# Turned rows copied by ScalarE, normalizations in another order, padding transfers among the loads of tiles, in the last expert layer

### What does the change do?

Three edits, all in `tail`:

1. `take_x` goes from VectorE to ScalarE. There it is an activation of the kind Copy, and stands in front of the gelu of the tile two before: `take_x(0)` and `take_x(1)` after the exponentials of group 2, then for each tile i first `take_x(i + 2)` and then the four gelu activations.
2. The H normalization of all eight tiles is on ScalarE; VectorE's four are gone, and so is VectorE's wait before them. `expand(1)` waits for the eighth of ScalarE's. The four N normalizations of ScalarE stand in front of the gelu of tile 5, no longer behind it.
3. SP loads tiles 9 to 12, waits for `pads_placed`, and then issues two padding transfers, the load of tile 13, two padding transfers, tile 14, and so on to tile 16. The wait for the landing of all padding stands behind that.

The whole diff:

```diff
--- before.py
+++ after.py
@@ -1713,8 +1713,14 @@
 
             @block.scalar
             def _(act):
+                def take_x(i):
+                    act.wait_ge(turned, i + 1)
+                    act.activation(xt[i % XT][:], turn[:, 0:P], ACT.Copy).then_inc(xt_made, 1)
+
                 def gelu(first, end):
                     for i in range(first, end):
+                        if i + 2 < USED:
+                            take_x(i + 2)
                         act.wait_ge(up_made, i + 1)
                         for c in range(FC):
                             made = act.activation(hidden[i % 2][:, c, :], up[i % 2][:, c * P:(c + 1) * P], ACT.Gelu,
@@ -1722,10 +1728,13 @@
                         made.then_inc(h_made, 1)
 
                 K.take_exps(act, 2)
+                take_x(0)
+                take_x(1)
                 gelu(0, 1)
-                H.normalize_act(act, range(4))
-                gelu(1, 6)
+                H.normalize_act(act, range(GT))
+                gelu(1, 5)
                 N.normalize_act(act, range(4, GT))
+                gelu(5, 6)
                 for half in range(2):
                     act.wait_ge(transposed, half + 1)
                     act.activation(T.xt[:, part(half), :], halves[0][:].rearrange("p (j t) -> p j t", t=P), ACT.Copy).then_inc(xt_taken, 1)
@@ -1742,10 +1751,6 @@
                 def table_of(n, first=0, end=TABLE_OPS):
                     for op in range(first, min(end, LAST_TABLE_OPS) if n == 2 else end):
                         K.table(dve, n, op)
-
-                def take_x(i):
-                    dve.wait_ge(turned, i + 1)
-                    dve.tensor_copy(xt[i % XT][:], turn[:, 0:P]).then_inc(xt_made, 1)
 
                 def take_weights(i):
                     e = dve.value_load(T.tile_expert[0:1, i:i + 1], min_val=0, max_val=E - 1)
@@ -1766,8 +1771,6 @@
                     for i in range(first, end):
                         if i >= 2:
                             give_out(i - 2)
-                        if i + 2 < USED:
-                            take_x(i + 2)
                         if EARLY <= i + 2 < USED:
                             take_weights(i + 2)
 
@@ -1779,10 +1782,7 @@
                     H.take_stats(dve, half)
 
                 def expand(half):
-                    if half == 0:
-                        dve.wait_ge(H.act_normed, 4)
-                    else:
-                        dve.wait_ge(H.dve_normed, 4)
+                    dve.wait_ge(H.act_normed, 4 * half + 4)
                     xn, x = T.xn[:, part(half), :], T.x[:, part(half), :]
                     dve.tensor_tensor(xn, xn, spread(T.rows[:, 1, :], [[0, 4], [1, D]]), ALU.mult).then_inc(x_scaled, 1)
                     dve.wait_ge(x_scaled, half + 1)
@@ -1796,12 +1796,8 @@
                 add(0)
                 add(1)
                 rank(2, 0, 5)
-                take_x(0)
-                take_x(1)
                 H.root(dve)
                 steps(0, 1)
-                dve.wait_ge(H.chain, H.ROOT_OPS)
-                H.normalize_dve(dve, range(4, GT))
                 rank(2, 5, RANK_OPS)
                 steps(1, 2)
                 expand(0)
@@ -1869,11 +1865,13 @@
                 load(*SETS[0])
                 sp.wait_ge(K.chain, TABLED[1])
                 sp.wait_ge(T.scattered[1], 16 * GT)
-                load(*SETS[1])
+                load(SETS[1][0], EARLY - 4)
                 sp.wait_ge(pads_placed, 1)
                 for e in range(E):
                     at = sp.value_load(K.pad_row[0:1, e:e + 1], min_val=e * RANKS * P, max_val=e * RANKS * P + TOK)
                     sp.dma_start(T.region[bass.ds(at, P), :], T.pad[:]).then_inc(T.padded, 16)
+                    if e % 2:
+                        load(EARLY - 4 + e // 2, EARLY - 3 + e // 2)
                 sp.wait_ge(T.padded, 16 * (SPARE + E))
                 sp.wait_ge(T.scattered[2], 16 * GT)
                 sp.wait_ge(K.chain, TABLED[2])
```

### What did one profiled run look like?

The page is one execution under the profiler, slowest core; times in us unless marked ns, Lnnn a source line. Parts: engine busy times, 40 slices in busy tenths (PEclk is TensorE's granted clock), DMA queues, the critical chain, the costliest instruction groups (busy, mean ns, idle before and its releaser), DMA issues. The chain is left out here.

```text
span 735.7 us, 17389 instructions
## 1 busy us (share of the span) xinstructions
PE 663.7 (90%) x5645; PEld 502.8 (68%) x5645; DVE 604.5 (82%) x2832; ACT 281.2 (38%) x962; POOL 279.7 (38%) x330
## 2 busy tenths in 40 slices
PE   8767999479999999999999999999999996775996
PEld 7657999455666666666667666566666556765995
DVE  6685777137999999999999999999989996952673
ACT  2414656332341114353435543431433322443553
POOL 1037553383432064253263244331223510645454
PEclk9767999787999999999999999999969776798899
DMA  9802222310000010000010000000000003565330
GB/s 280 221 12 55 77 71 62 90 40 1 1 2 1 1 30 2 1 3 1 1 31 2 1 2 26 20 17 1 1 1 17 30 16 126 171 195 178 94 98 20
DMA packets 37880, 36.79 MB, mean 50 GB/s; under 512 B 5821, under 2 KB 31905, under 8 KB 37792
## 3 DMA queue, kind: packets, MB, share of 16 engines
q1 hardware_dynamic: 32256, 24.66, 11.6%
q0 software_dynamic: 5056, 10.99, 5.3%
q10 hardware_dynamic: 480, 0.04, 0.1%
HBM read 17.10 MB, written 13.42 MB: 41 GB/s over the span
## 5 line engine op out<-in xcount | busy, mean ns | idle before, releaser
L1529 DVE CUSTOM_DVE_ANT_0 sc_state<-sc_scaled,bank 128x128 f32<-128x128 f32 x1024 | 247.0, 283 | 17.8 <-PE bank L1147 16.8
L1521 DVE TENSOR_TENSOR sc_scaled<-sc_state,bank 128x128 f32<-128x128 f32 x1024 | 244.6, 280 | 0.0
L1147 PE MATMUL bank<-sc_xd,sc_wb 32*128 32x256 f32 x1024 | 188.4, 422 | 5.7 <-DVE sc_state L1529 5.4
L1147 PEld LDWEIGHTS bank<-sc_xd,sc_wb 32*128 32x128 f32 x1024 | 113.1, 193 | 72.5 <-issue 45.8
L1162 PE MATMUL bank<-sc_state,sc_cm 128*32 128x128 f32 x2048 | 86.4, 289 | 3.0 <-DVE sc_state L1529 3.0
L1145 PE MATMUL bank<-in_t,ident 128*128 128x256 f32 x256 | 85.2, 416 | 1.5 <-issue 0.8
L1162 PEld LDWEIGHTS bank<-sc_state,sc_cm 128*32 128x32 f32 x2048 | 50.1, 112 | 47.8 <-DVE sc_scaled L1521 20.5
L1397 POOL TENSOR_TENSOR xt<-sc_yc,z 128x256 f32<-128x256 f32 x15 | 10.8, 723 | 157.3 <-ACT sc_yc L1263 157.3
L1720 ACT ACTIVATE ta_hidden<-bank,ta_weights 128x128 f32<-128x128 f32 x156 | 44.5, 368 | 53.7 <-PE bank L1659 53.7
L807 ACT ACTIVATE e_hidden<-bank,e_weights 128x128 f32<-128x128 f32 x156 | 44.5, 368 | 35.1 <-PE bank L773 35.1
L1145 PEld LDWEIGHTS bank<-in_t,ident 128*128 128x128 f32 x256 | 44.8, 202 | 13.4 <-issue 5.6
(11 more groups left out here) (312 smaller groups left out, 995.3 us busy)
## 6 DMA issues: line engine op xcount, KB each, us to landing
ta_weights<-tables SPq DMA_DIRECT2D x17, 322.0 KB, 2.6
ta_rows<-region SPq DMA_DIRECT2D x39, 129.0 KB, 2.1
ffn_out<-e_outs SPq DMA_DIRECT2D x39, 64.0 KB, 1.5
row<-L_attn_x SPq DMA_DIRECT2D x4, 512.0 KB, 6.3
tables<-L_ffn_W SPq DMA_DIRECT2D x1, 2048.0 KB, 8.5
tables<-L_ffn_W SPq DMA_DIRECT2D x8, 256.0 KB, 7.5
tokens<-row SPq DMA_DIRECT2D x4, 512.0 KB, 6.2
region<-pad SPq DMA_DIRECT2D x15, 129.0 KB, 2.8
```

What stands on the lines that cost most here:

```text
L1147: last = pe.matmul(u_bank[pair % 4][:, h * 256:(h + 1) * 256], wb[rows, m, h, a, :], xd[rows, m, :, :].rearrange("p i d -> p (i d)"), star ...
L1521: dve.tensor_tensor(scaled[:, h, :], state[:, old, h, :], decay[:, h, :], ALU.mult).then_inc(steps, 1)
L1529: dve._custom_dve(ADD_CLIP, out=state[:, new, h, :], in0=scaled[:, h, :], in1=u_bank[pair % 4][:, at:at + D], s0=10.0, s1=-10.0).then_inc( ...
```

### What were the times without the change?

| | |
|---|---|
| median of three runs | 738.49 us |
| the profiled execution | 737.4 us |
| its span | 735.7 us |
| PE busy | 663.7 us (90%) |
| VectorE busy | 604.5 us (82%) |
| ScalarE busy | 281.2 us (38%) |
| POOL busy | 279.7 us (38%) |
| rows of a tile, issue to landing | 2.1 us (39 transfers) |
| weights of a tile, issue to landing | 2.6 us (17 transfers) |
| padding, issue to landing | 2.8 us (15 transfers; 7 of them earlier) |

### What happened to the run time?

The edit saved 0.72% of the run time.

Twenty runs of each: the median is 735.98 us (730.12 to 742.06) against 739.59 us (736.17 to 748.32) before. The ratio is 0.9928, with a 95% interval of 0.9905 to 0.995; that is 5.3 us of 739.59. (The ratio is taken over undisturbed executions alone, so it is not the quotient of the medians; the profiles of the runs with filled waits, with six paddings and the first with four are of disturbed executions.) The profiled execution has a span of 729.3 us for 735.7 us.

A forecast was written before the change was run, and what follows sets the result against it. Bound by VectorE's small operations, then SP's queue, then TensorE from 679.12 us. Stage 15 as if begun at 675.8 (672.7 + 1.9 + 1.2) against 682.0: 6.1 us less, 731.3 profiled, median 732.4, range 730.0 to 736.5.

The forecast's parts named there:

- VectorE's chain: VectorE's small operations up to table 1: fewer copies and normalizations make table 1 ready at 641.1 us, 2.1 earlier.
- N normalization and ranking: ScalarE's N normalizations follow the root at once: last group's scores near 642.6 us, `pads_placed` about 650.6 for 653.66.
- SP: SP's queue: padding starts at 651.5 us, paddings and four loads last 19.2, tile 17's rows leave at 671.5 for 677.06.
- a handing over: Before SP's padding: 0.7 us added, since SP and `pads_placed` were expected to arrive together, at 650.8 and about 650.6.
- The three gains named (table, stall, landing): Tile 17's rows on SP: 2.1 us from the table, 2.2 from the stall before tile 14, some 2 from padding's landing.
- Stage 14: TensorE's stage 14 begins when tile 16's weights land, 2.6 us behind their issue, at 672.7 us.
- the rival with late loads: Loads late behind padding: tile 16 takes 4.7 us to land, clock low, gain 2.3 us, 736.2; chance 0.12.
- The clock in stage 14: TensorE, waiting between tiles 12 to 16, loses 1.2 us to the low clock, with 0 and 2.9 as ends.
- the rival with the high clock: TensorE's clock stays high, no loss in stage 14: gain 7.3 us, 731.2; chance 0.12.
- ScalarE's cover: Even stretch: the 0.28 us copy fits ScalarE's 0.77 us idle time per tile, idle near 0.5 remains, no cost.
- The slower rival: TensorE at half clock in stages 3 to 7 makes the ranking 6 us later: loss 1.6 us, 740.1; chance 0.08.

The follow-up runs named there:

- filled waits: Changed kernel with eight unused products behind each of stages 11, 12 and 13: ratio to before 0.9889, layer 118.9 us.
- six paddings: Changed kernel with six of the eight paddings issued by ScalarE and two by SP: ratio to before 0.9812, layer 112.6 us.
- the first with four: Changed kernel with four of the eight paddings issued by ScalarE, first run: ratio to before 0.9779, layer 112.7 us.
- the block again: Changed kernel with all eight paddings in one block between the loads of tiles 12 and 13, second run: ratio to before 0.9865, layer 119.9 us.

### Why was the prediction right, and where its terms were off?

The forecast was 6.1 us less, 732.4 for 738.49. Measured are 5.3 less by the ratio, which would make 733.2 of 738.49; the median of the changed kernel, 735.98, lies within the range but near its upper end, and that of before was 739.59 this time. The profiled execution was forecast at 731.3 us and took 730.99, which is closer than the terms are: the layer gained 7.5 us and not 6.1, and the code ahead of it took 1.07 us longer. That part of the agreement is luck.

The times below are in the frame of before, 1.07 us off those of the changed profile.

- *VectorE's chain*: table 1 forecast at 641.1, measured 640.7. Right.
- *N normalization and ranking*: scores forecast at 642.6, measured 642.6; `pad_row` 650.6, measured 649.9. Right, but the reason is broader than the text has it: undone alone, the normalizations delay the scores by 1.4 us and table 1 by only 0.3, the copies by 2.8 and 1.5.
- *SP*: padding from 651.5, measured 650.4. I had added 0.7 us for a handing over that did not take place: `pad_row` was there half a microsecond before SP, so table 1 and four loads set the start. In three other runs (the changed kernel again, the block again, the filled waits) SP did wait for `pad_row`, 0.6 to 2.2 us. From the first padding to tile 17's rows 20.0 forecast, 20.9 measured, so that they leave at 671.3 for 671.5. The three gains named (table, stall, landing) are each seen: undoing SP's order brings the stall and the landing back.
- *Stage 14*: forecast at 672.7, measured 672.4; the weights of tile 16 landed 2.50 us behind their issue, for 2.6, so the rival with late loads did not come.
- *The clock in stage 14* is the term that was mis-sized: 1.2 us of loss forecast, none measured. Stage 13, behind a wait of 1.59 us, did run at 0.50; stage 14, behind one of 1.10 us, took 1.97 us. The Trainium skill ("TensorE: Matmul & The Clock Gate", section "HAM oscillation — how this bites in real kernels") tells of a loop of short bursts of products with waits for transfers between them, in which each burst begins at the low clock; here the trace agrees in stage 13 and not in stage 14. TensorE was back at 1.00 when tile 16 landed, as the last two windows above show, where the earlier trace rows have 0.50. So the layer gained 7.5 us, as the rival with the high clock had it (7.3), and not 6.1. In the run with the old normalizations the same place lost 1.7 us, so this term can come; in the second run of the changed kernel stage 14 took 1.97 us again.
- *ScalarE's cover*: forecast idle time near 0.5 us in an even tile, measured 0.59, and the stage still takes 1.90 us. Right.
- *The slower rival*: with both ScalarE edits `pad_row` never came later than 41.1 us into the layer; before has 42.3.

The whole kernel gained 5.3 us by the ratio and the layer 7.5 us in the profile. The gap is not settled. The kernel before has one profile, of which the run with SP's order alone repeats the two first stretches (31.6 and 42.5 us for 31.8 and 42.3). One part of the gap is shown, the ranking that comes 2 to 3 us late in some executions (below); how often it does so in the kernel before is not known.

### What carries over to other kernels?

A queue that issues many small transfers has a price for each, here 1.2 us for a padding and 2.4 us for a tile's two loads, and a wait in that queue is best filled with issues that need nothing of what is waited for. Look whether another engine's queue has a hole at that time: four paddings moved to ScalarE took another 4.1 to 4.3 us off the layer, more than half of what the whole change had gained (7.5). What is moved to another engine for the sake of an early chain must be followed to the last thing that the chain releases: 1.1 us of normalizations and a few copies of 0.28 us were worth 3.5 us at the padding, whose first transfer leaves 43.3 us into the layer with SP's order alone and 39.8 in the changed kernel. The padding starts at the later of two things, `pad_row` and SP's way through the loads ahead of it: `pad_row` had gained 3.7 us, and SP came to it half a microsecond after it was ready.

### What did the runs show of the hardware?

One landing and the clock together split the executions in two. In nine runs the code ahead of `pad_row` was the same. In six of them it was ready 38.1 to 39.0 us into the layer, in three 40.8 to 41.1. Tile 9 decides it: TensorE waited 0.3 to 1.0 us for its load in the six and 1.8 to 2.0 us in the three. Its turning on TensorE, in the second run with four paddings by ScalarE and in the second run of the block, 33.4 and 34.9 us into the layer:

```profile
643.26 0.33 PE L1650 MATMUL bank<-ident,ta_rows 128*128 128x128 f32 x1 [0.65 <-DMA ta_weights<-tables]
```

```profile
645.84 0.33 PE L1650 MATMUL bank<-ident,ta_rows 128*128 128x128 f32 x1 [1.90 <-DMA ta_weights<-tables]
```

The weights had left 2.5 and 3.8 us before. The windows of the two from 33 us (early) and 36 us (late) into the layer show what follows: with 0.65 us of waiting the clock is 1.00 in stage 7, with 1.90 us it is 0.52, and the counts that the ranking needs come 2.7 us later:

```profile
642.83:645.83 3.00, 2.34 (x20) 2.21 (x21) 1.94 (x8) 2.43 (x6) 0.00 (x0) 1.00 0.62 199
```

```profile
646.93:649.93 3.00, 2.86 (x16) 2.67 (x15) 0.40 (x2) 2.24 (x6) 0.00 (x0) 0.52 0.58 194
```

So a landing 1.2 us later, within the spread of these loads (2.4 to 4.7 us), cost twice that. Why it is late in some executions is open; no run here tried it. Nor is it the only way to a slow stage 7: with the normalizations as before and with the copies on VectorE the clock was 0.54 (649 to 652) and 0.57 (648 to 651) in that stage, behind waits of 0.39 and 0.32 us for tile 9.
